# A graph kernel on one core: the edge lists are read once, turned by TensorE and kept in SBUF, instead of being read in small groups in each of the two layers

**Profile.** One profiled execution on the slowest core, in us unless ns is written; L12 is line 12 of the kernel. 1 busy time (PEld: TensorE's weight loads), 2 busy tenths in 40 slices (PEclk: granted clock), 3 DMA queues, 4 the chain that ended last, 5 costly groups with the idle time before them and its releaser, 6 DMA issues.

```text
span 4032.5 us, 58846 instructions
## 1 busy us (share of the span) xinstructions
PE 2578.4 (64%) x14343; PEld 2212.5 (55%) x14344; DVE 2050.4 (51%) x3777; ACT 508.3 (13%) x1241; POOL 2981.3 (74%) x3191
## 2 busy tenths in 40 slices
PE   6777766666666666667555565566566555665665
PEld 5556555555555555555445555555555555655664
DVE  5433334343443444445455555565656666666566
ACT  3211112121222222222200000000000000000000
POOL 4777777777777777777757777777777777777775
PEclk8876777777777777777767777777777777777777
DMA  4222222222222222222212222222222222222221
GB/s 89 41 40 40 40 42 44 40 42 40 42 42 36 42 42 42 42 42 48 39 28 28 28 28 28 28 30 28 30 28 30 30 30 30 30 30 30 30 30 29
DMA packets 506023, 147.38 MB, mean 37 GB/s; under 512 B 403216, under 2 KB 455684, under 8 KB 505994
## 3 DMA queue, kind: packets, MB, share of 16 engines
q0 software_dynamic: 100096, 102.60, 14.4%
q1 hardware_dynamic: 405016, 44.31, 8.0%
q10 hardware_dynamic: 882, 0.13, 0.0%
HBM read 137.18 MB, written 9.62 MB: 36 GB/s over the span
## 4 chain that ended last, share of the span: by engine, by line
POOL 54%; issue 21%; PE 9%; DVE 8%; DVEq 3%; DMA 2%; ACT 1%; POOLq 1%; ACTq 0%; SPq 0%
POOL rows L499 54%; PE ps_fin L1187 1%; PE ps_agg L1098 1%; PE ps_o L1089 1%; DVEq L736 1%; DMA rows<-node_table,src_ix 1%; PE ps_agg L1104 1%; PE ps_z L1077 1%; DVE work L969 1%; PE ps_o L1030 1%; DVE work L769 1%; DVE hid L818 1%; DVEq L778 1%; DVE work L883 1%; DVE work L882 1%
## 5 line engine op out<-in xcount | busy, mean ns | idle before, releaser
L499 POOL DMA_INDIRECT rows<-node_table,src_ix x3128 | 2959.7, 946 | 980.8 <-issue 942.9
L1104 PE MATMUL ps_agg<-work 128*128 128x128 f32 x6256 | 1102.6, 349 | 747.4 <-DVE work L969 744.8
L1104 PEld LDWEIGHTS ps_agg<-work 128*128 128x128 f32 x6256 | 1018.0, 255 | 831.1 <-DVE work L969 829.4
L969 DVE TENSOR_TENSOR work<-rows,ps_z 128x1024 f32<-128x1024 f32 x391 | 476.1, 1218 | 530.7 <-DMA rows<-node_table,src_ix 529.5
L769 DVE TENSOR_TENSOR work<-ps_x,rel 128x512 f32<-128x512 f32 x782 | 540.9, 692 | 376.1 <-DVE acc L783 259.9
L1098 PE MATMUL ps_agg<-work 128*64 128x128 f32 x3128 | 567.7, 341 | 13.6 <-issue 12.6
L1098 PEld LDWEIGHTS ps_agg<-work 128*64 128x64 f32 x3128 | 451.6, 174 | 104.2 <-issue 102.1
L1085 PE MATMUL ps_o<-b2e,ones 3*128 3x256 bf16 x391 | 122.7, 314 | 593.5 <-DVE hid L818 592.0
L825 DVE TENSOR_TENSOR work<-ps_o,rows 128x256 f32<-128x256 f32 x391 | 164.9, 422 | 569.1 <-DMA rows<-node_table,src_ix 565.9
L1085 PEld LDWEIGHTS ps_o<-b2e,ones 3*128 3x128 bf16 x391 | 36.5, 93 | 705.4 <-DVE hid L818 697.0
L783 DVE TENSOR_TENSOR acc<-acc,ps_agg 64x128 f32 (+1 forms) x782 | 270.0, 345 | 207.6 <-PE ps_agg L1104 106.1
(11 more groups left out here) (105 smaller groups left out, 1060.1 us busy)
## 6 DMA issues: line engine op xcount, KB each, us to landing
rows<-node_table,src_ix POOLq DMA_INDIRECT x3128, 2.4
attr<-in_edge_attr_dram SPq DMA_DIRECT2D x78, 320.0 KB
node_table<-x_sb SPq DMA_DIRECT2D x14, 224.0 KB, 2.5
node_table<-work SPq DMA_DIRECT2D x24, 128.0 KB, 2.0
out_dram<-x_sb SPq DMA_DIRECT2D x13, 224.0 KB
src_ix<-in_src_dram SPq DMA_DIRECT2D x156, 10.0 KB
dst_ix<-in_dst_dram SPq DMA_DIRECT2D x156, 10.0 KB, 2.5
attr<-in_edge_type_dram SPq DMA_DIRECT2D x78, 10.0 KB, 2.3
```

The source lines that it names most:

```text
L499: nc.gpsimd.indirect_dma_start(rows[0:n, slot_of(u), j, :], None, table, bass.IndirectOffsetOnAxis(ap=src_ix[0:n, half_of(u), col : col + ...
L969: nc.vector.tensor_tensor(scaled[:, ring, :, :, :], rows[:, slot_of(u), :, :].rearrange("p j (o f) -> p j o f", o=1).to_broadcast([P, J, B ...
L1104: last = nc.tensor.matmul(bank[:, pr * P : (pr + 1) * P], scaled[:, ring, j, 2 * pr : 2 * pr + 2, :].rearrange("p b f -> p (b f)"), hot[:, ...
```

**Old kernel.**

| what | before |
|---|---|
| time, median of 3 (lowest to highest) | 4027.75 us (4027.38 to 4028.03) |
| time of the profiled execution | 4034.36 us |
| its span in the profile | 4032.5 us |
| GpSimd (POOL) busy | 2981.3 us, 74% |
| TensorE (PE) busy | 2578.4 us, 64% |
| VectorE (DVE) busy | 2050.4 us, 51% |
| ScalarE (ACT) busy | 508.3 us, 13% |
| DMA packets, all queues | 506,023; 147.38 MB |
| of them under 512 bytes | 403,216 |
| chain that ended last, by engine | POOL 54%, issue 21%, PE 9%, DVE 8%, DVEq 3%, DMA 2% |

**Task.**

```python
# layer 0
x_t  = leaky_relu(x @ W1n + b1n) @ W2n + b2n             # per node
e_t  = leaky_relu(edge_attr @ W1e + b1e) @ W2e + b2e     # per edge
agg  = segment_sum(x_t[src] * e_t * dp_scale, dst, 12500)
x    = layernorm(x + (norm(x + agg * res_w) * gamma + beta))
# layer 1
xw   = einsum('ni,rio->rno', x, einsum('rb,bio->rio', w_comp, weight))
agg  = segment_sum(xw[edge_type, src] * edge_weight, dst, 12500)
x    = layernorm(x + relu(agg + h_bias))
```

**Patch.** All four edge lists are read whole at the start, one tile of 512 edges per partition, into a part of the accumulator that layer 1 uses later. VectorE casts three of them to float32. TensorE turns each so that four edges of every tile stand on each partition, by 16 to 20 small matrix products a list against the identity, into four PSUM banks; VectorE subtracts each tile's base from the targets on the way to SBUF, and ScalarE copies sources, types and weights. Targets, types and weights stay in SBUF for both layers. The sources are stored to DRAM group by group, and each group comes back by one DMA of 80 bytes per partition; only the first two groups of layer 0 and the tails still come straight from the input. A group's index load now waits for the gathers that used its buffer to land, instead of for the messages. TensorE's edge work waits for the last copy (`list_taken` 15), ScalarE's for the store of the sources (`src_stored`).

The diff, cut to its core (the rest is declarations, pads and the calls that follow from them):

```diff
+    src_groups = nc.dram_tensor("src_groups", (FULL // GROUP, P, GROUP * J), i32, kind="Internal").ap()
...
-        dst_list = acc[:, 1, 0 : (RC + 2) * ST].bitcast(i32)
-        dst_rows = dst_list[:, 0 : RC * ST].rearrange("p (c e) -> p c e", c=RC)
-        dst_rows_r = dst_list[0:R_REST, RC * ST : (RC + 1) * ST]
-        dst_rows_t = dst_list[0:1, (RC + 1) * ST : (RC + 1) * ST + TAIL_P * J]
+        DST, SRC, TYPE, WEIGHT = range(4)
+        RCH = RC + 2
+        raw_lists = acc[:, 1, 0 : 4 * RCH * ST].rearrange("p (n c e) -> p n c e", n=4, c=RCH)
+        int_lists = acc[:, 1, 0 : 3 * RCH * ST].bitcast(i32).rearrange("p (n c e) -> p n c e", n=3, c=RCH)
+        src_turned = acc[:, 1, 4 * RCH * ST : 4 * RCH * ST + TILES * J].bitcast(i32).rearrange("p (t j) -> p t j", j=J)
         rows = sb("rows", [P, BODY, J, F])
         attr = sb("attr", [P, 2, GROUP, J * DE])
         src_ix = sb("src_ix", [P, 2, GROUP * J], i32)
-        dst_ix = sb("dst_ix", [P, 2, GROUP * J], i32)
         GJ = GROUP * J
-        attr_flat = attr[:, :, :, :].rearrange("p h s k -> p (h s k)")
-        etype = attr_flat[:, 0 : 2 * GJ].bitcast(i32).rearrange("p (h e) -> p h e", h=2)
-        enorm = attr_flat[:, 2 * GJ : 4 * GJ].rearrange("p (h e) -> p h e", h=2)
-        rel = sb("rel", [P, 2, GROUP, J])
-        rel_x = sb("rel_x", [P, J])
+        rel = sb("rel", [P, TILES + 1, J])
+        etype = sb("etype", [P, TILES + GROUP - 1, J])
+        enorm = sb("enorm", [P, TILES + GROUP - 1, J])
...
+        list_banks = [ps_o[0], ps_o[1], ps_z, ps_fin]
...
-            sp.dma_start(
-                dst_rows, dst[0 : RC * P * ST].rearrange("(c p e) -> p c e", c=RC, p=P)
-            ).then_inc(s_rows, 16)
-            sp.dma_start(
-                dst_rows_r, dst[RC * P * ST : FULL * ST].rearrange("(p e) -> p e", e=ST)
-            ).then_inc(s_rows, 16)
-            sp.dma_start(
-                dst_rows_t, dst[FULL * ST : E].rearrange("(o e) -> o e", o=1)
-            ).then_inc(s_rows, 16)
             sp.dma_start(x_sb[:, CUT : NB - 1, :], x_main[:, CUT:, :]).then_inc(s_x_rest, 16)
             sp.dma_start(x_sb[0:LAST_ROWS, NB - 1, :], x[(NB - 1) * P : N, :]).then_inc(s_x_rest, 16)
-            def load_group(l, h, g):
+            def load_list(n, a):
+                o = raw_lists if n == WEIGHT else int_lists
                 sp.dma_start(
-                    src_ix[:, h, :].rearrange("p (s j) -> p s j", j=J), grouped(src)[g]
-                ).then_inc(src_loaded[l][h], 16)
+                    o[:, n, 0:RC, :], a[0 : RC * P * ST].rearrange("(c p e) -> p c e", c=RC, p=P)
+                ).then_inc(s_lists, 16)
                 sp.dma_start(
-                    dst_ix[:, h, :].rearrange("p (s j) -> p s j", j=J), grouped(dst)[g]
-                ).then_inc(dst_loaded[l][h], 16)
-                if l == 0:
-                    sp.dma_start(attr[:, h, :, :], attr_groups[g]).then_inc(attr_loaded[h], 16)
-                else:
-                    sp.dma_start(
-                        etype[:, h, :].rearrange("p (s j) -> p s j", j=J), grouped(edge_type)[g]
-                    ).then_inc(type_loaded[h], 16)
-                    sp.dma_start(
-                        enorm[:, h, :].rearrange("p (s j) -> p s j", j=J), grouped(weight_flat)[g]
-                    ).then_inc(norm_loaded[h], 16)
+                    o[0:R_REST, n, RC, :], a[RC * P * ST : FULL * ST].rearrange("(p e) -> p e", e=ST)
+                ).then_inc(s_lists, 16)
+                sp.dma_start(
+                    o[0:1, n, RC + 1, 0 : TAIL_P * J], a[FULL * ST : E].rearrange("(o e) -> o e", o=1)
+                ).then_inc(s_lists, 16)
+            def load_src(l, h, g):
+                sp.dma_start(src_ix[:, h, :], src_groups[g]).then_inc(src_loaded[l][h], 16)
+            def load_attr(h, g):
+                sp.dma_start(attr[:, h, :, :], attr_groups[g]).then_inc(attr_loaded[h], 16)
             def load_tail(l):
                 sp.dma_start(src_ix[0:TAIL_P, 0, 0:J], rest(src)).then_inc(src_loaded[l][0], 16)
-                sp.dma_start(dst_ix[0:TAIL_P, 0, 0:J], rest(dst)).then_inc(dst_loaded[l][0], 16)
                 if l == 0:
                     sp.dma_start(attr[0:TAIL_P, 0, 0, :], attr_rest).then_inc(attr_loaded[0], 16)
-                else:
-                    sp.dma_start(etype[0:TAIL_P, 0, 0:J], rest(edge_type)).then_inc(type_loaded[0], 16)
-                    sp.dma_start(enorm[0:TAIL_P, 0, 0:J], rest(weight_flat)).then_inc(norm_loaded[0], 16)
+            def half_gathered(l, h, i):
+                for u in range(h * GROUP, (h + 1) * GROUP):
+                    sp.wait_ge(gathered[l][u], uses(i, u) * ALL_GATHERS)
+                sp.sem_inc(loads_begun, 1)
             done, limit = (sp.alloc_register(f"sp_{n}") for n in ("done", "limit"))
             table2_chunks = node_table2.rearrange("(c b p) f -> c p b f", c=CHUNKS, p=P)
                 sp.reg_mov(done, 0)
                 with sp.Fori(0, BODIES - 1) as i:
                     for h in range(2):
-                        sp.wait_ge(msg_ready[l], i * BODY + (h + 1) * GROUP)
-                        load_group(l, h, i * 2 + (2 + h))
+                        half_gathered(l, h, i)
+                        load_src(l, h, i * 2 + (2 + h))
+                        if l == 0:
+                            sp.wait_ge(transposed, i * BODY + (h + 1) * GROUP)
+                            load_attr(h, i * 2 + (2 + h))
...
+                half_gathered(l, 0, BODIES - 1)
+                if l == 0:
+                    sp.wait_ge(transposed, (BODIES - 1) * BODY + GROUP)
                 load_tail(l)
...
-                load_group(0, h, h)
+                sp.dma_start(
+                    src_ix[:, h, :].rearrange("p (s j) -> p s j", j=J), grouped(src)[h]
+                ).then_inc(src_loaded[0][h], 16)
+                load_attr(h, h)
+            for n, a in enumerate((dst, src, edge_type, weight_flat)):
+                load_list(n, a)
...
+            sp.wait_ge(list_taken, 5)
+            sp.dma_start(
+                src_groups.rearrange("g p e -> p g e"),
+                src_turned[:, 0:FULL, :].rearrange("p (g s) j -> p g (s j)", s=GROUP),
+            ).then_inc(src_stored, 16)
+            sp.wait_ge(src_stored, 16)
             layer_loads(0)
-            sp.wait_ge(msg_ready[0], TILES)
-            for h in range(2):
-                load_group(1, h, h)
+            half_gathered(0, 1, BODIES - 1)
+            load_src(1, 1, 1)
+            sp.wait_ge(gathered[0][0], (BODIES + 1) * ALL_GATHERS)
+            load_src(1, 0, 0)
...
+            act.wait_ge(s_pads, 3)
+            for n, o in enumerate((src_turned, etype, enorm)):
+                for c, bank in enumerate(list_banks):
+                    act.wait_ge(list_turned, (n + 1) * 4 + c + 1)
+                    t = min(P, FULL - c * P)
+                    turned = bank[:, :].rearrange("p (j t) -> p t j", j=J)
+                    nc.scalar.copy(o[:, c * P : c * P + t, :], turned[:, 0:t, :]).then_inc(list_taken, 1)
+                nc.scalar.copy(o[0:TAIL_P, FULL, :], turned[0:TAIL_P, t, :]).then_inc(list_taken, 1)
+            act.wait_ge(src_stored, 16)
...
-            dve.wait_ge(s_rows, 16 * 3)
+            dve.wait_ge(s_lists, 16 * 12)
...
+            for n in (DST, SRC, TYPE):
+                nc.vector.tensor_copy(raw_lists[:, n, 0:RC, :], int_lists[:, n, 0:RC, :]).then_inc(lists_cast, 1)
+            whole = slice(0, 3)
+            nc.vector.tensor_copy(
+                raw_lists[0:R_REST, whole, RC, :], int_lists[0:R_REST, whole, RC, :]).then_inc(lists_cast, 1)
+            nc.vector.tensor_copy(
+                raw_lists[0:1, whole, RC + 1, 0 : TAIL_P * J], int_lists[0:1, whole, RC + 1, 0 : TAIL_P * J]
+            ).then_inc(lists_cast, 1)
...
+            def relative(o, turned, t, n):
+                rows_p = o.shape[0]
+                return nc.vector.tensor_tensor(
+                    o, turned,
+                    base[0:rows_p, t : t + n].rearrange("p (t o) -> p t o", o=1).to_broadcast([rows_p, n, J]),
+                    ALU.subtract,
+                )
+            dve.wait_ge(s_pads, 3)
+            for c, bank in enumerate(list_banks):
+                dve.wait_ge(list_turned, c + 1)
+                n = min(P, FULL - c * P)
+                turned = bank[:, :].rearrange("p (j t) -> p t j", j=J)
+                link(relative(rel[:, c * P : c * P + n, :], turned[:, 0:n, :], c * P, n))
+                if n == P:
+                    dve.sem_inc(rel_taken, 1)
+            link(relative(rel[0:TAIL_P, FULL : FULL + 1, :], turned[0:TAIL_P, n : n + 1, :], FULL, 1))
+            dve.sem_inc(rel_taken, 1)
...
-            def relative(l, i, u):
-                h = half_of(u)
-                dve.wait_ge(dst_loaded[l][h], uses(i, u) * 16)
-                s = tile_of(i, u)
-                nc.vector.tensor_tensor(
-                    rel[:, h, :, :],
```

(121 more changed lines are left out.)

**Forecast.** GpSimd's gathers were taken to bound both layers. A stall of 3 us, a little for a later start and a few tenths saved at the ends added 4 us to 4027.75: 4032 us, range 4025 to 4044.

**Effect.** The kernel needs nearly the same time, 0.47% more.

The changed kernel takes 4046.55 us (median of 8 runs, 4044.29 to 4048.66) against 4027.56 us of the kernel before beside it (4025.51 to 4030.45). The ratio is 1.0047, 95% interval 1.0036 to 1.0058: 19 us slower. It lies 2.55 us above the range that was forecast. The profiled execution took 4051.46 us, with a span of 4049.6 us against 4032.5 before. Both profiled executions are among the longest of their kernel (5 and 7 us above the median).

A forecast was written before the change was run, and what follows sets the result against it.

The forecast's parts named there:

- what bounds the kernel: Both layers: GpSimd's 3128 gathers, 1.25 us each, set the same pace; nothing expected of fewer small DMA pieces.
- the place and the mechanism: Start of layer 0: first message 20 us later, slack 17 us, so a stall of 3 us, up to 8.
- the price of the turning: Before edge work: 20 products of the spans took 5.11 us, so four lists of 20 take 20 to 24 us.
- The second term: Store of the turned sources before edge work: sources turned by about 106 us, 9,984 pieces of 80 bytes take 10 us.
- way to a slower end: Source store takes 40 us instead of 10: first message near 154 us, GpSimd stands 30 us, time 4058 us.
- Two misses that nearly cancel: Start of the turning: VectorE's spans done at 86.5 us, casts take some 7.5 us, to 94.
- a little: Start of the kernel: a little added for a later start behind 2.4 MB of lists.
- The ends: Gap between layers and kernel end: left alone but for under 1 us of VectorE target work at each layer's last tile.

**Why the prediction was wrong.**

**The outcome and its cause.** The time rose from 4027.56 to 4046.55 us; a rise to 4032 was forecast, and at most 4044. The main cause is the first part of layer 0: turning four lists occupies TensorE from 95.5 to 131.3 us and the store of the turned sources lands just before 133.2, and edge work waits for both, the two gates. The first message ends at 140.6 us instead of 107.3, while GpSimd's ten buffers last until 129.1, so GpSimd, which bounds the kernel, stands 12.4 us ahead of its 41st gather, the first that reuses a buffer. With both gates taken away (only the targets turned, types and weights zero, no store) the stall was gone and the time 4032.47 us. With half of the turning taken away alone it was 4042.91, with the store taken away alone 4046.2.

**Right: what bounds the kernel.** The prediction said that gathers every 1.25 us set both layers and that fewer small DMA pieces bring nothing. The trace agrees: pieces under 512 bytes fell by two thirds, and from the 41st gather to the last of layer 0 it is 1905.74 us against 1905.40, in layer 1 1955.35 against 1955.47.

**Right: the place and the mechanism.** It said that only the start grows, that ten tiles of buffers hide 17 us of it, and that the rest is a stall of the 41st gather. So it was for 12.1 us of the 17.1 between the two spans; only the size was off.

**The step that failed: the price of the turning.** The prediction took a row of "x20" matmuls in 5.11 us of the kernel before as 20 products and priced four lists of 20 products at 20 to 24 us. The code behind that row makes 10 calls for 20 records: a float32 product is two records here. A list has 20 calls, so 40 records, and took 8.9 us; four took 35.8 us. The price per record was about right, 0.26 us for the products of 128x128 and 0.20 for those of few rows. The granted clock doesn't explain the miss: it was 0.50 in the row that was priced and 0.69 in the mean over the turning. This term alone moves the edge work from 119 to over 131 us, and once the 17 us of slack are used up every further microsecond goes into the end: without the store, by the turning alone, the stall was 11.7 us.

**The second term: the store.** 9,984 pieces of 80 bytes were put at 10 us, from no row; they took 19.2. The sources were also ready later, at 113.7 us instead of 106. The prediction's way to a slower end named this store at 40 us. It is a gate of its own, for with half of the turning left out it still left a stall of 9.8 us; but beside the whole turning, which ended 1.4 us ahead of it, it cost next to nothing.

**Two misses that nearly cancel.** The turning was expected to start at 94 us and started at 95.5. That is luck: the casts took 4.6 us instead of 7.5, but the start was 4 us late, and what the turning waited for were the products of the spans, which ended at 95.6.

**Overlooked: the order of the loads.** The change moved the target list behind the last part of x, so that 2.2 MB of x was issued at 1.9 us, ahead of the node constants issued up to 5.3. The last of these is used at 16.3 us instead of 12.2, and the first gather starts at 78.02 instead of 74.05. With only the target list put back ahead of x the first gather started at 73.70 and the kernel took 4039.66 us. The prediction had put this at "a little", and to the 2.4 MB of lists; the lists are not it, for they were loaded in that run too. The Trainium skill, "DMA: Bandwidth & Descriptors", section "Issuing engines are not separate DMA queues", says that DMAs started by ScalarE and SyncE end up on the same 16 DMA engines and interleave. The trace agrees: the constants are on ScalarE's queue, x on SyncE's, and the one delays the other by 4 us.

**Overlooked: casts that hold up gathers.** Between 90.2 and 94.8 us VectorE casts the lists, and the three gathers that begin in this stretch take 1.47, 1.27 and 1.22 us instead of 0.95, 1.1 us in sum. The reductions of the target list just before, 84.0 to 89.5 us, slow none. With only the targets cast, one gather was slow, at 1.29 us. The Trainium skill, "SBUF — State Buffer", section "SBUF: two separate sides", says that a VectorE copy in a mode with two ports keeps GpSimd from writing its descriptors. The trace agrees as far as it goes; the mode of the casts is not in it.

**The ends.** In the profiled execution the gap between the layers was 2.4 us shorter and the end 2.0 us longer. Neither is a steady effect: in the five other kernels that were run the gap was 22.6 to 25.6 us and the end 20.6 to 22.0. Of the end, 1.8 us are the last 28 matmul records, 6.21 us against 4.43: the granted clock was 0.50 in all of them, against 0.72 in the kernel before, where it fell from 1.00 to 0.50 on the way.

**The sum with the measured terms.** 4.0 for the start, 1.1 for the casts, 12.1 for the stall, 0.2 for the loops and -0.3 for the gap and the end make the 17.1 us between the spans. The medians differ by 19.0 us; the other 1.9 are within what the runs of one kernel differ by (4.4 to 4.9 us). With all of the causes undone at once (both gates, order and two casts, with types and weights zero) the time was 4028.54 us against 4027.64 beside it.

**What to carry to other kernels.**

Before work is put ahead of a loop, compare its length with the slack that the loop's buffers give, counted to the first reuse of a buffer: up to there it is free, beyond it every microsecond counts. Count the calls behind a row's "x20" in the code before the row is used as a price. Where two preparations run side by side, each will look harmless when it is removed alone, so remove both; and where loads are reordered, ask which small transfer now stands behind a large one.

**What the runs showed of the hardware that was not expected.**

- A float32 product against the identity is two matmul records here, of 0.26 us each at 128x128 and of 0.20 us with few rows, when they follow one another closely (24 and 16 of them in 8.9 us).
- The pace of the gathers has two levels among the seven traces: 1905.4 to 1905.7 and 1955.0 to 1955.5 us for the two loops in three of them, 1901.2 to 1902.3 and 1951.5 to 1951.7 in four. The kernel before and the changed kernel are both of the slower level. The three executions at that level are 4.9 to 6.8 us above the median of their kernel, the four others from 2.1 below to 1.2 above. What sets it wasn't tried.
- The store of 9,984 pieces of 80 bytes from SBUF to DRAM, beside the gathers, took 19.2 us in one execution and 16.5 and 16.9 in two others. As an estimate, if all 16 engines share the pieces evenly, that is 26 to 31 ns of one engine per piece (19.2 x 16 / 9,984). What sets the difference wasn't tried.
- A constant of 512 bytes landed 11 us after its issue with the 2.2 MB of x ahead of it, and 7 us after it with the 0.8 MB of the target list ahead.
- VectorE casts of 128x1536 from int32 to float32 take 0.91 us each (2.74 for three), about half of the 1.75 us of a reduction of the same size. Gathers that begin during them take 0.3 to 0.5 us longer, and one that began during the casts on 6 and 1 partitions after them 0.3; gathers during the reductions don't.
